# A transformer layer on eight cores: the first LayerNorm of unit p+2 gets its statistics on ScalarE inside the gate groups, and its transposes at the start of the down products

## The diff under test

LN1 of units 6 and later (`a >= ST + 2`) is made in another way. The mean and the variance come from two ScalarE passes over each row block with an accumulator (`x1_mean`, `x1_var`), set into gate groups 4 to 6; row blocks 2 and 3 are applied in group 7, row blocks 0 and 1 behind the groups, and the four transposes stand ahead of those of LN3. `ln1` leaves VectorE for these units and `diff_7` goes from GpSimd to VectorE, in halves. The sums for product 1 go to a buffer of their own, `hs`, and not to `xT1`, so that the transposes into `xT1` needn't wait for product 1. The x rows of unit p+2 are loaded earlier, each pair as soon as its own stores are done.

```diff
@@ SyncE: stores and loads
-                    if k == (8 if p < ST else 11):
+                    if k == 8:
...
-                    at = 10 if p < ST else 14
-                    if k in range(at, at + 10, 3) and p + 3 < units:
-                        if k == at:
-                            eng.wait_ge(d_o[p % 3], 64 * (p // 3 + 1))
-                        load_x(p + 3, (k - at) // 3)
+                    if p < ST - 1:
+                        if k in (10, 13, 16, 19):
+                            next_x(p, (k - 10) // 3)
+                    elif k in (10, 12, 13, 15):
+                        next_x(p, {10: 2, 12: 3, 13: 0, 15: 1}[k])
@@ GpSimd
                         if more:
                             l2(a, 0, 2)
+                        if p + 2 < units:
+                            l1(p + 2, 2, 2)
+                        if more:
                             l2(a, 2, 2)
-                            l3(a, 0, 2)
-                            l3(a, 2, 2)
+                        if p + 2 < units:
+                            l1(p + 2, 0, 2)
+                        if more:
+                            l3(a, 0, 1)
+                            l3(a, 1, 1)
                         if reload:
...
-                        diff_7(p, 0, 3)
-                        diff_7(p, 3, 6)
-                        if p + 2 < units:
-                            l1(p + 2, 0, 2)
-                        diff_7(p, 6, 9)
-                        diff_7(p, 9, 12)
-                        if p + 2 < units:
-                            l1(p + 2, 2, 2)
+                        if more:
+                            l3(a, 2, 2)
@@ VectorE, behind the groups
                         sum_5(p, 6, 12)
-                        if a + 1 < units:
-                            ln1(a + 1, 0)
                         for t in range(2):
                             down_w(p, t)
-                        if a + 1 < units:
-                            for j in (1, 2, 3):
-                                ln1(a + 1, j)
+                        diff_7(p, 0, 6)
+                        diff_7(p, 6, 12)
@@ ScalarE
+                def x1_mean(a, j):
...
+                    eng.activation(
+                        yy[:, 0:D], xrow(a, j), AF.Identity, scale=-1.0 / (32 * D),
+                        accum_out=st(MV1 + 2 * j)).then_inc(a_s1, 1)
+
+                def x1_var(a, j):
...
+                    eng.activation(
+                        yy[:, D:2 * D], xrow(a, j), AF.Square, bias=st(MV1 + 2 * j), scale=1.0 / 32,
+                        accum_out=st(MV1 + 2 * j + 1)).then_inc(a_q1, 1)
...
                 def x3_apply(a, j):
...
+                    if a > ST:
+                        eng.wait_ge(d_t[j], x1_turned(min(a + 1, units - 1)))
...
                 def groups(p):
...
# after m2_copy:     m 5: x1_mean(0)   m 6: x1_var(3)   m 7: x1_apply(2)
# after silu part 3: m 4: x1_mean(2)   m 5: x1_mean(1)  m 6: x1_var(0)  m 7: x1_apply(3)
# after silu part 4: m 4: x1_mean(3)   m 5: x1_var(2)   m 6: x1_var(1)  m 7: x1_turn(2)
@@ ScalarE, behind the groups
                         groups(p)
+                        if nxt:
+                            x1_turn(a + 1, 3)
+                            x1_apply(a + 1, 0)
+                            x1_turn(a + 1, 0)
+                            x1_apply(a + 1, 1)
+                            x1_turn(a + 1, 1)
+                        if more:
+                            x3_apply(a, 0)
+                            x3_turn(a, 0)
                         for t in range(2):
                             down_copy(p, t)
                         if more:
-                            for j in range(4):
+                            for j in (1, 2, 3):
                                 x3_apply(a, j)
                                 x3_turn(a, j)
                         for t in range(2):
                             evict_21(p, t)
-                        if nxt:
-                            for j in (0, 1):
-                                x1_apply(a + 1, j)
-                                x1_turn(a + 1, j)
                         for t in range(2):
                             evict_12(p, t)
-                        if nxt:
-                            for j in (2, 3):
-                                x1_apply(a + 1, j)
-                                x1_turn(a + 1, j)
```

More of the change, by code:

```diff
@@ L106, in build_nc @@
             stage = pctx.enter_context(nc.sbuf_tensor("stage", [128, 2 * D], BF16))
+        with contextlib.ExitStack() as pctx:
+            hs = pctx.enter_context(nc.sbuf_tensor("hs", [128, HCN * 128], BF16))
         uw = E(nc.sbuf_tensor("uw", [128, 2 * 512], F32))
+        silu = E(nc.sbuf_tensor("silu", [128, 2 * 512], BF16))
         with contextlib.ExitStack() as pctx:
@@ L112, in build_nc @@
         yy = E(nc.sbuf_tensor("yy", [128, 2 * D], F32))
-        silu = E(nc.sbuf_tensor("silu", [128, 2 * 512], BF16))
         bo = E(nc.sbuf_tensor("bo_sb", [128, D], F32))
@@ L144, in build_nc @@
         d_x = [[sem(f"dx{s}{j}") for j in range(4)] for s in range(3)]
-        d_o = [sem(f"do{s}") for s in range(3)]
+        d_o = [[sem(f"do{s}{r}") for r in range(2)] for s in range(3)]
         d_q = [sem(f"dq{i}") for i in range(3)]
@@ L213, in build_nc @@
         a_d2 = sem("ad2")
+        a_s1 = sem("as1")
+        a_q1 = sem("aq1")
         g_ch = sem("gch")
@@ L219, in build_nc @@
         g_l4 = sem("gl4")
-        g_hs = sem("ghs")
         def cast(n):
@@ L352, in pos, with pos1, x1_turned, x3_turned @@
             return j if p < ST else (j + 2) % 4
+        def pos1(a, j):
+            return j if a < ST + 2 else (j + 2) % 4
+        def x1_turned(a):
+            return 16 * (2 * a - 3 if a < ST + 2 else 2 * a - 4)
+        def x3_turned(a):
+            if a <= ST:
+                return 32 * (a - 1)
+            return 16 * (2 * a - 1 if a + 1 < units else 2 * a - 2)
         def y_tile(p, j):
@@ L389, in store @@
                     eng.wait_ge(v_o, 4 * p + pos(p, j) + 1)
-                    eng.dma_start(out=out_d[b, s, :], in_=xrow(p, j)).then_inc(d_o[p % 3], 16)
+                    eng.dma_start(out=out_d[b, s, :], in_=xrow(p, j)).then_inc(d_o[p % 3][j // 2], 16)
                 def load_gu(n):
@@ L450, in load_down_block, with next_x @@
                         out=block_slot(n), in_=scr_w[DPAIRS // 2 * STREAMED.index(i) + j]).then_inc(d_b[n % SLOTS], 16)
+                def next_x(p, j):
+                    if p + 3 < units:
+                        eng.wait_ge(d_o[p % 3][j // 2], 32 * (p // 3 + 1))
+                        load_x(p + 3, j)
                 def outs_and_ins(p, k):
@@ L498, in _ @@
                     if n:
-                        eng.wait_ge(d_o[s], 64 * n)
+                        for r in range(2):
+                            eng.wait_ge(d_o[s][r], 32 * n)
             @block.gpsimd
@@ L537, in l1 @@
                 def l1(a, j, w):
-                    eng.wait_ge(v_l1, 4 * a + j + w)
-                    if a:
+                    if a < ST + 2:
+                        eng.wait_ge(v_l1, 4 * a + j + w)
+                    else:
+                        eng.wait_ge(a_q1, 4 * (a - ST - 2) + pos1(a, j) + w)
+                    if a >= ST + 2:
+                        eng.wait_ge(a_x1, 4 * a)
+                    elif a:
                         eng.wait_ge(a_x1, 4 * (a - 1) + j + w)
@@ L542, in l1 @@
                     eng.tensor_scalar(
-                        st(T1 + j, w), stats[:, MV1 + 2 * j:MV1 + 2 * j + 2 * w:2], -1.0, None, ALU.mult).then_inc(g_ch, 1)
+                        st(T1 + j, w), stats[:, MV1 + 2 * j:MV1 + 2 * j + 2 * w:2], -1.0 if a < ST + 2 else 32.0, None,
+                        ALU.mult).then_inc(g_ch, 1)
                     step()
@@ L580, in l4 @@
                     eng.tensor_scalar(st(B4 + j, w), st(T4 + j, w), -1.0, None, ALU.mult).then_inc(g_l4, w)
[L582 to L587, removed]
                 eng.wait_ge(v_one, 1)
@@ L719, in proj_q @@
                             for j in range(4):
-                                eng.wait_ge(d_t[j], 32 * (a - 2) + 16)
+                                eng.wait_ge(d_t[j], x1_turned(a) if a < ST + 2 else x3_turned(a - 1))
                         if a == 1:
@@ L918, in tokens @@
                     if i in (1, 2):
-                        return (xT1 if i == 1 else xs)[:, 256 * m + o:256 * m + o + 128]
+                        return (hs if i == 1 else xs)[:, 256 * m + o:256 * m + o + 128]
                     half_of, chunk = {3: (0, 0), 5: (0, 0), 4: (1, 1), 6: (1, 0), 7: (0, 1)}[i]
@@ L968, in down_products @@
                     kept_product(p, 3)
-                    eng.wait_ge(v_hs, 8 * q + 2)
+                    eng.wait_ge(v_hs, 10 * q + 2)
                     kept_product(p, 2)
-                    eng.wait_ge(v_hs, 8 * q + 4)
+                    eng.wait_ge(v_hs, 10 * q + 4)
                     streamed_product(p, 1)
@@ L975, in down_products @@
```

(85 more changed lines are left out.)

## What the kernel has to compute

```python
def _layernorm(x, axis=-1, eps=1e-5):
    m = jnp.mean(x, axis=axis, keepdims=True)
    v = jnp.var(x, axis=axis, keepdims=True)
    return (x - m) / jnp.sqrt(v + eps)

# attention: 16 heads of 64, segments of 512, dilation 4 (head h takes rows h % 4, 4 + h % 4, ... of a segment)
scores = jnp.einsum('bnshd,bnshd->bnsh', Qs, Ks) * scaling      # elementwise over rows
probs = jax.nn.softmax(scores, axis=2)                         # over the 128 rows of a segment
out = (probs[..., None] * Vs)  ...  @ Wo + bo

# feed-forward: integer weights times 1/127, HIDDEN = 3072
h = jax.nn.silu(x @ wg.T) * (x @ wu.T);  ffn = h @ wd.T

x = x + _layernorm(attn(_layernorm(x)))
x = x + _layernorm(ffn(_layernorm(x)))
```

## The kernel as it stood

| what | before |
|---|---|
| time, median of 3 runs (lowest to highest) | 2317.08 us (2316.55 to 2319.57) |
| the profiled execution's own time | 2325.6 us |
| its span, slowest core (range over the 8 cores) | 2324.1 us (2302.4 to 2324.1) |
| busy share of the span: PE, DVE, ACT, POOL | 92%, 66%, 32%, 16% |
| mean granted TensorE clock of the slowest core | 0.97 |
| granted clock in one down stage: 1470 to 1476, 1476 to 1479, 1479 to 1482 us | 1.00, 0.55, 0.88 |

### Profiler output for the unedited kernel

How to read it: one execution, slowest core, us unless ns; L and a number is a source line. 1 busy time by engine, 2 the same in 40 slices (tenths; PEclk the granted TensorE clock), 3 DMA queues, 4 the chain that set the end, 5 groups by cost and what they waited for, 6 DMA issues and landing times.

```text
span 2324.1 us, 42750 instructions; the slowest of 8 cores (2302.4 to 2324.1 us)
## 1 busy us (share of the span) xinstructions
PE 2136.7 (92%) x12482; PEld 1225.9 (53%) x12690; DVE 1542.0 (66%) x2719; ACT 736.6 (32%) x1127; POOL 382.8 (16%) x715
## 2 busy tenths in 40 slices
PE   6999899898999898996999989996999979989897
PEld 4544344343465464653646556573664736556473
DVE  6534544636568677784787878775786867868655
ACT  3323132131242332422333242331423324242221
POOL 4222021120101203031030201203012020210202
PEclk9999999999999999997999999998999999999999
DMA  9997858969376888887887877888778877777783
GB/s 194 153 204 175 218 105 182 228 153 252 94 214 195 193 257 186 220 228 186 258 199 234 219 201 243 213 260 179 195 234 204 265 166 230 218 189 236 150 273 117
DMA packets 326466, 471.65 MB, mean 203 GB/s; under 512 B 141536, under 2 KB 145632, under 8 KB 326240
## 3 DMA queue, kind: packets, MB, share of 16 engines
q1 hardware_dynamic: 191264, 386.48, 55.4%
q0 software_dynamic: 16128, 52.44, 14.0%
q10 hardware_dynamic: 118848, 29.98, 8.9%
HBM read 434.71 MB, written 57.15 MB: 212 GB/s over the span
## 4 chain that ended last, share of the span: by engine, by line
PE 72%; DMA 7%; ACTq 6%; DVE 6%; issue 4%; ACT 3%; POOL 1%; SPq 0%; DVEq 0%; POOLq 0%
PE pf L816 16%; PE pf L827 13%; PE pa L939 8%; PE pf L912 6%; PE pa L708 6%; PE pa L816 6%; PE pf L800 5%; PE pf L804 5%; ACTq L1613 4%; PE pf L952 2%; PE pa L773 2%; ACTq L1608 2%; DMA xT<-xh 2%; ACT xh L1591 2%; PE pf L939 1%
## 5 line engine op out<-in xcount | busy, mean ns | idle before, releaser
L816 PE MATMUL pf<-xs,gu 128*128 128x256 bf16 x3072 | 385.3, 273 | 10.1 <-DVE yy L1255 8.3
L827 PE MATMUL pf<-xT,gu 128*128 128x512 bf16 x1473 | 352.7, 379 | 3.4
L816 PEld LDWEIGHTS pf<-xs,gu 128*128 128x128 bf16 x3072 | 299.1, 98 | 72.5 <-issue 23.2
L532 POOL TENSOR_SCALAR stats<-stats 128x2 f32<-128x2 f32 (+2 forms) x135 | 46.7, 346 | 1536.1 <-DVE stats L1081 1528.2
L939 PE MATMUL pa<-wd_sb,h 128*128 128x512 bf16 x831 | 209.3, 405 | 78.4 <-ACT y L1739 72.8
L827 PEld LDWEIGHTS pf<-xT,gu 128*128 128x128 bf16 x1536 | 150.2, 98 | 157.0 <-issue 0.5
L939 PEld LDWEIGHTS pa<-wd_sb,h 128*128 128x128 bf16 x864 | 88.1, 103 | 193.9 <-issue 110.5
L1676 ACT ACTIVATE silu<-uw 128x256 bf16<-128x256 f32 x192 | 79.8, 416 | 345.0 <-DVE uw L1308 216.9
L708 PE MATMUL pa<-xT,wqkv_sb 128*128 128x512 bf16 x709 | 166.4, 379 | 5.1 <-DMA wqkv_sb<-wqkv 1.7
L1161 DVE TENSOR_TENSOR h<-silu,pf 128x512 bf16<-128x512 bf16 x96 | 66.0, 687 | 150.7 <-PE pf L804 112.8
L1676 ACT ACTIVATE silu<-pf 128x512 bf16<-128x512 f32 x192 | 91.5, 488 | 172.2 <-PE pf L827 150.2
(11 more groups left out here) (138 smaller groups left out, 3463.2 us busy)
## 6 DMA issues: line engine op xcount, KB each, us to landing
gu<-scr_s SPq DMA_DIRECT2D x672, 256.0 KB, 4.8
gu<-scr_w SPq DMA_DIRECT2D x216, 256.0 KB, 5.7
gu<-scr_gu SPq DMA_DIRECT2D x192, 256.0 KB, 4.5
x<-x SPq DMA_DIRECT2D x64, 512.0 KB, 7.2
out<-x SPq DMA_DIRECT2D x64, 512.0 KB, 5.4
gu<-wgu POOLq DMA_DIRECT2D x48, 512.0 KB, 11.4
wqkv_sb<-wqkv POOLq DMA_DIRECT2D x12, 512.0 KB, 15.2
gux<-wgu POOLq DMA_DIRECT2D x12, 512.0 KB, 9.7
```

Of the source, the lines that this page charges most:

```text
L816: ins = eng.matmul(bank[:, 256 * g:256 * g + 256], w[:, o:o + 128], rhs[:, c, :], start=(i < 3 and g == 0 and c == 0), stop=(c == 3), skip ...
L827: ins = eng.matmul(bank[:], w[:, 128 * kc:128 * kc + 128], half(xT3, kc), start=(kc == 0), stop=(kc == KC - 1))
```

## A guess before measuring

The prediction took TensorE to bound the kernel. Gains of 91 us (72.8 eviction wait, 18 slow clock), less 24 for reload phases and 9 for VectorE, net 58 us: 2259 us, range 2222 to 2294.

## On the chip

Run time went down by 2.3%.

| what | before | after |
|---|---|---|
| median time of the comparison | 2317.08 us | 2263.40 us |
| ratio after to before, 95% interval | | 0.9769, 0.9742 to 0.9797 |
| span of the profiled execution, slowest core | 2324.1 us | 2259.0 us |
| busy: PE, DVE, ACT, POOL | 92%, 66%, 32%, 16% | 95%, 67%, 36%, 15% |
| mean granted clock of the slowest core | 0.97 | 0.983 |

A forecast was written before the change was run, and what follows sets the result against it.

The forecast's parts named there:

- tight new order: Down stage, ScalarE: two applies, three transposes and a wait for a landing precede product 4's copy, 15.5 us into the stage.
- The step that failed: Down stage: product 5's eviction stands behind the next-but-one unit's LayerNorm applies and transposes on ScalarE; freeing it removes 72.8 us.
- The eviction's wait: Last down product, 11 phases: TensorE's wait for ScalarE's eviction of product 5's bank falls away, 72.8 us.
- The slow clock: Product after the eviction wait: 6.97 us returns to 5.34 us at full clock in 11 phases, 18 us gained.
- The statistics passes on ScalarE: Eight added ScalarE passes of about 1.24 us cost little, fitting gaps such as 1.63 us before a silu.
- The two phases with a reload: Weight-reload phases: a transpose's issue holds ScalarE 24.45 us; each keeps about 12 us despite the earlier reload, 24 us taken back.
- VectorE as the next limit: VectorE's sums for the next unit become the next limit: 9 phases x 1 us, 9 us taken back.
- The rival: Down stage: late transposes hold ScalarE before product 4's copy, some 10 us in 11 phases; about 2336 us, chance slower 0.07.

## Afterwards

### Why the time was predicted well and the reason was only half right

**The main cause.** The kernel is 2.3% faster (0.9769) mostly because the third LayerNorm (LN3) of the next unit starts earlier in the down stage, the seven products that end a phase. The prediction counted this reordering only as part of a tight new order and as an earlier reload. In the kernel before, this alone (GpSimd makes its rows 0 and 1 singly, the weight reload follows row 1, ScalarE applies and transposes row 0 ahead of the copy for product 4) gave 0.9732 (0.9687 to 0.9776), the whole gain. Taken out of the changed kernel, with all the rest left in, it left 0.9897: 1.3 of the 2.3% went. All the rest of the change, the move of the first LayerNorm (LN1) above all, is the smaller part: worth 1.0% without the earlier LN3, and nothing that these runs can see beside it.

**How LN3 sets the end of the stage.** It sets it twice. ScalarE stands in the issue of the last LN3 transposes before it can evict products 4 and 5 (take their sums out of TensorE's output banks, which product 7 needs again); and VectorE waits for these transposes to land before it makes the sums for the next unit, behind which, in its program order, stand the last sums of this one. In the 11 down stages these issues held ScalarE for 153.3 us before, 113.5 us after the change, and 99.8 us with LN3 earlier alone. From the issue to the landing an LN3 transpose took 11.2, 8.1 and 7.5 us in the median of the whole run, in the same order. VectorE's first sum moved from 39.2 us behind product 3's first matmul to 34.6 us and 32.9 us.

**The step that failed: which work holds the eviction.** The prediction put the 72.8 us that product 7 waited for the eviction of product 5, and 18 us of slow clock behind it, down to LN1's applies and transposes that stand ahead of the eviction on ScalarE. The wait did vanish. But with the eviction alone moved ahead of LN1 it vanished too (6.8 us were left), and the time fell by 0.28% only, with an interval that holds no change (0.9938 to 1.0006): TensorE then waited 57.8 us for VectorE's last sums instead. And with LN3 earlier alone, half of LN1's work still ahead of the eviction, the wait was 18.7 us. Nor did LN1's applies wait much for VectorE's statistics and GpSimd, as the prediction had it: 11.0 us in the whole run. One run seems to speak for the prediction: the changed kernel with LN1 put back around the eviction lost all of the gain (0.9995, an eviction wait of 81.8 us). But that run also put LN3's first row back behind the copy for product 4, and there LN1's applies waited for LN3's transposes, 5.99 us in one row of phase 8.

The wait list named the last engine in the way, not the one behind it. The hint stood in the trace before. In phase 9 ScalarE spent 3.77 and 3.62 us in the issues of the last two LN3 transposes (L1613), just before the eviction of product 4 (L1732); and VectorE idled 161.4 us in all for the transposes ahead of its sums `xs` (L1278), more than twice the wait that the prediction started from:

```profile
1459.36 3.77 ACTq L1613 DMA_TRANSPOSE xT<-xh  x1
...
1464.65 3.62 ACTq L1613 DMA_TRANSPOSE xT<-xh  x1
1468.38 0.60 ACT L1732 ACTIVATE yy<-pa 128x512 f32<-128x512 f32 x1 [3.85 <-issue]
```
```profile
L1278 DVE TENSOR_TENSOR xs<-xT 128x1024 bf16<-128x1024 bf16 x60 | 37.2, 686 | 161.4 <-DMA xT<-xh 161.4
```

**The sum, term by term.** Forecast -58 us, measured -53.7 us in the median (2317.08 to 2263.40). That the total came so close is partly luck, as the terms below show.
- The eviction's wait, 72.8 us, to nothing: right in size, though not for the reason given. The slow clock, 18 us, left product 7, which took 5.34 us after, for 6.97 us; but part of it came back behind the product, where TensorE now waits: eight matmuls of the next gate group took 1.63 us there for 1.03 us, at a granted clock of 0.57.
- The statistics passes on ScalarE, free: right. Gate groups 4 to 6, with their new passes, take the time that they took, 11.29, 10.43 and 9.81 us in phase 10 before and after. A pass for the mean takes 1.05 us and 0.19 us for reading its accumulator, and fits the gaps.
- The two phases with a reload, taken back at 24 us: near in size, by luck, since no row stood behind the 12 us a phase. Over the 36.3 us of a stage without any wait they lost 50.6 us in all before (123.2 - 72.6) and lose 20.0 us after. With LN3 and the reload put back these phases took 123.3 us again.
- VectorE as the next limit, 9 us: named, and undersized. TensorE's waits for its last and first sums grew from 14.2 to 43.4 us, and the gate groups behind a down stage took 24.3 us more, of which 21.4 us in the first groups of ten of the phases (131.2 us before, 152.6 us after), some of it the wait for the first sums and the slow clock.

**What was not the cause.** With the quarter differences put back on GpSimd the changed kernel kept its time (0.9765). With all statistics on VectorE and the first LayerNorm late, an earlier third LayerNorm and a free eviction gave 0.9752. With LN1's transposes cut to an eighth in the changed kernel the ratio was 0.9721, so they cost at most about 0.5% where they now are.

**The rival.** The prediction's road to a slower kernel was ScalarE held, waiting for an LN1 transpose, until product 4 is late. ScalarE does wait there (1.93 us in the stage of phase 9), but TensorE has no wait for that copy.

**What stays open.** Row 0's early transpose and the earlier reload were moved together. The phases tell them apart in part: with LN3 earlier alone 64.8 of the 85.6 us won in the down stages lie in the nine phases that have no reload. And with LN1 put back around the eviction and row 0 late, but the reload still early, the two reload phases took 106.3 us for 123.2 and the other nine 423.5 us for 408.5. The longer gate groups go with the free eviction and not with a short stage: with the eviction alone moved they took 1020.1 us behind stages of 502.3 us, with LN3 earlier alone 1006.1 us behind stages of 446.1 us. The trace shows the wait and the slow clock behind product 7 in place of ahead of it; no run tried this by itself.

### What to carry to other kernels

Removing the wait at the top of a list is worth what the next gate leaves: before a prediction, look for a second chain that ends near the same moment, here an engine that sat idle 161.4 us for transposes. Move one piece alone, too: 0.9732 came from an edit of a dozen lines, and the larger change around it added nothing that these runs can see. ScalarE was held by the issue of a transpose for 1.25 us at best and for 24.45 us while weights were reloaded, so the order of issue on such an engine is also an order of its work.

### What the runs showed of the hardware

In the kernel before, the DMA engines move little at the start of the down stage of phase 9 and are full from its middle on. Three stretches (us, busy of PE, PEld, DVE, ACT, POOL, clock, DMA share, GB/s):

```profile
1441.00:1452.00 11.00, 10.95 (x53) 5.09 (x53) 10.46 (x16) 1.08 (x3) 2.73 (x4) 1.00 0.22 74
1452.00:1460.00 8.00, 7.95 (x37) 3.63 (x37) 7.69 (x13) 4.14 (x4) 3.24 (x5) 1.00 0.86 130
1460.00:1475.00 15.00, 12.61 (x57) 5.39 (x56) 8.15 (x17) 4.69 (x5) 8.28 (x12) 1.00 1.17 267
```

A transpose of one row block issued in the first stretch would meet a share of 0.22; all four of LN3 were issued in the second and third. What that does to them, for the LN3 transposes of the whole run, before (issue on ScalarE in ns, and us from issue to landing):

```profile
L1613 ACTq DMA_TRANSPOSE xT<-xh x56: 1247/1425/24445, 315.2 to 2167.3; - x56
...
DMA to landing us min/median/max: 3.0/11.2/31.8
```

and with LN3 earlier alone:

```profile
L1615 ACTq DMA_TRANSPOSE xT<-xh x56: 1246/1249/14187, 316.7 to 2102.0; - x56
...
DMA to landing us min/median/max: 3.0/7.5/22.9
```

I had not expected that the issue itself grows from 1.25 us to 24.45 us (the longest stands in phase 10, which reloads weights) and that ScalarE starts nothing else meanwhile. In phase 9 the first two of the four issues took 1.25 and 1.27 us, the last two 3.77 and 3.62 us; whether the DMA share or the transposes still under way hold an issue, no run tells apart. The Trainium skill, page "DMA: Bandwidth & Descriptors", section "Queues, rings and completion order", says that the queues of SyncE and ScalarE are rings on the same 16 DMA engines, and that an engine takes turns between the queues that have work. The trace agrees as far as it goes: the same transpose lands in 3.0 us at best; the four of phase 9, issued where the share is 0.86 and 1.17, landed in 8.0 to 12.3 us, and the worst, 31.8 us, is in phase 10, beside the reload.
